# Second-GEMM matmuls of the FFN, issued three tiles later

### What is the reference?

```python
h = jnp.einsum('bsd,df->bsf', x, w1) + b1      # 1024 -> 4096
h = float2fix(h, MANT_BITS)                    # round to multiples of 2^-8
h = pwlin_gelu_basic(h, MANT_BITS, MANT_BITS)  # GELU, linear between 33 points, rounded
h = float2fix(h, MANT_BITS)
out = jnp.einsum('bsf,fd->bsd', h, w2) + b2    # 4096 -> 1024
return float2fix(out, MANT_BITS)
```

### Which lines change?

The 4 matmuls of column half 0 become a function. In iteration `ft` it is called for tile `ft - 3`, and for the last three tiles after the loop. Their wait for `yt` goes with them. Operations, operands and counts are as before.

```diff
-                    wait("tensor", "cDV", dvq)
-                    for tt in range(4):
-                        off2 = 512 * (3 + tt)
-                        if ft == 0:
-                            wait_drain("tensor", ("o", tt))
-                        inc("tensor", "cPE", 1,
-                            lambda t, ft=ft, tt=tt, off2=off2:
-                            t.matmul(pf[:, off2:off2 + 512], yt[:, ft, 128 * tt:128 * (tt + 1)],
-                                     w2b[:, ft, 0:512],
-                                     start=(ft == 0), stop=False))
+
+                    def w2_sl0_partial(ftw):
+                        wait("tensor", "cDV", fill[("yt", ftw)])
+                        for tt in range(4):
+                            off2 = 512 * (3 + tt)
+                            if ftw == 0:
+                                wait_drain("tensor", ("o", tt))
+                            inc("tensor", "cPE", 1,
+                                lambda t, ftw=ftw, tt=tt, off2=off2:
+                                t.matmul(pf[:, off2:off2 + 512], yt[:, ftw, 128 * tt:128 * (tt + 1)],
+                                         w2b[:, ftw, 0:512],
+                                         start=(ftw == 0), stop=False))
+
+                    if ft >= 3:
+                        w2_sl0_partial(ft - 3)
+                for ftw in range(NF - 3, NF):
+                    w2_sl0_partial(ftw)
```

### What did one profiled run look like?

The page is one execution under the profiler, slowest core; times in us unless marked ns, Lnnn a source line. Parts: engine busy times, 40 slices in busy tenths (PEclk is TensorE's granted clock), DMA queues, the critical chain, the costliest instruction groups (busy, mean ns, idle before and its releaser), DMA issues.

```text
span 5585.5 us, 27625 instructions; the slowest of 8 cores (5548.0 to 5585.5 us)
## 1 busy us (share of the span) xinstructions
PE 2500.9 (45%) x8086; PEld 904.8 (16%) x8086; DVE 1696.3 (30%) x3204; ACT 680.3 (12%) x1097; POOL 116.2 (2%) x168
## 2 busy tenths in 40 slices
PE   1138776687651334333433433343343343334334
PEld 1013322233210111111111111111111111111111
DVE  0242203221131332333233233333323323332332
ACT  0110012000120110111011011111101101110110
POOL 0000011000120000000000000000000000000000
PEclk9769878778875666666666666666666666666666
DMA  9650004300055001000100100100010010001001
GB/s 110 129 124 16 1 0 144 67 15 1 16 167 97 0 0 51 2 0 13 41 0 0 53 0 0 34 19 0 0 53 0 0 34 19 0 0 57 0 0 42
DMA packets 195071, 182.29 MB, mean 33 GB/s; under 512 B 156390, under 2 KB 156518, under 8 KB 193386
## 3 DMA queue, kind: packets, MB, share of 16 engines
q1 hardware_dynamic: 170540, 105.03, 7.8%
q0 software_dynamic: 5952, 33.56, 4.6%
q10 hardware_dynamic: 18432, 41.95, 2.0%
HBM read 134.36 MB, written 58.72 MB: 35 GB/s over the span
## 4 chain that ended last, share of the span: by engine, by line
PE 41%; DVE 26%; ACT 10%; issue 6%; DMA 5%; another core or an unknown queue 5%; SPq 3%; DVEq 1%; POOL 1%; ACTq 0%; POOLq 0%
PE pf L803 14%; PE pf L866 8%; PE pf L485 4%; PE pf L883 4%; DMA ys<-fX 3%; PE pf L628 3%; PE pf L520 2%; PE pf L569 2%; DVE yt L855 2%; DVE hs0f L847 2%; DVE hs0f L844 2%; DVE hs0f L841 2%; ACT hs0f L813 2%; DVE hs1f L847 2%
## 5 line engine op out<-in xcount | busy, mean ns | idle before, releaser
L866 PE MATMUL pf<-w2b,yt 128*128 128x512 bf16 x1024 | 477.5, 621 | 2154.4 <-DVE yt L855 2154.4
L803 PE MATMUL pf<-z2cm,w1b 128*128 128x512 bf16 x2048 | 828.9, 577 | 117.6 <-DMA w2b<-w 117.6
L866 PEld LDWEIGHTS pf<-w2b,yt 128*128 128x128 bf16 x1024 | 111.9, 127 | 2472.0 <-issue 2471.6
L803 PEld LDWEIGHTS pf<-z2cm,w1b 128*128 128x128 bf16 x2048 | 291.2, 143 | 648.4 <-issue 622.3
L820 DVE CAST hs0i<-hs0f 128x512 int32<-128x512 f32 x128 | 54.6, 427 | 850.7 <-ACT hs0f L813 850.7
L883 PE MATMUL pf<-w2b,yt 128*128 128x512 bf16 x1024 | 248.5, 404 | 132.1 <-DVE fY1I L908 132.1
L813 ACT ACTIVATE hs0f<-pf,st_b1adj 128x512 f32<-128x512 f32 x128 | 88.0, 687 | 1675.5 <-PE pf L803 1158.6
L820 DVE CAST hs1i<-hs1f 128x512 int32<-128x512 f32 x128 | 54.6, 427 | 780.7 <-ACT hs1f L813 780.7
L485 PE MATMUL pf<-W1q,xcm 128*128 128x512 bf16 x1024 | 245.3, 395 | 48.0 <-DVE xcm L466 48.0
L813 ACT ACTIVATE hs1f<-pf,st_b1adj 128x512 f32<-128x512 f32 x128 | 88.0, 687 | 1122.5 <-PE pf L803 1122.5
L908 DVE CAST fY1I<-pf 128x512 int32<-128x512 f32 x64 | 44.3, 692 | 434.9 <-PE pf L892 255.6
(11 more groups left out here) (124 smaller groups left out, 2381.5 us busy)
## 6 DMA issues: line engine op xcount, KB each, us to landing
xst<-xs SPq DMA_DIRECT2D x64, 512.0 KB, 3.6
x1b<-x1scr SPq DMA_DIRECT2D x64, 512.0 KB, 3.8
x1scr<-x1t ACTq DMA_DIRECT2D x32, 512.0 KB, 3.9
ys<-fX ACTq DMA_DIRECT2D x64, 256.0 KB, 3.5
x16scr<-xs POOLq DMA_DIRECT2D x2, 4096.0 KB, 62.8
z2scr<-z2t ACTq DMA_DIRECT2D x32, 256.0 KB, 2.2
w1b<-w POOLq DMA_DIRECT2D x8, 1024.0 KB, 31.2
w2b<-w POOLq DMA_DIRECT2D x8, 1024.0 KB, 75.7
```

The costliest lines, as they stand in the source:

```text
L803: t.matmul(pf[:, off:off + 512], w1b[:, j, 128 * ft:128 * (ft + 1)], z2cm[:, j, :], start=(j == 0), stop=(j == ND - 1)))
L866: t.matmul(pf[:, off2:off2 + 512], yt[:, ft, 128 * tt:128 * (tt + 1)], w2b[:, ft, 0:512], start=(ft == 0), stop=False))
```

### What were the times without the change?

| what | value |
|---|---|
| time before, median of 2 runs | 5573.64 us (5561.29 to 5586.0) |
| the profiled execution's own time | 5587.15 us |
| its span, slowest core | 5585.5 us |
| PE, DVE, ACT busy | 2500.9, 1696.3, 680.3 us |
| mean granted TensorE clock, core 7 | 0.689 |

### What happened to the run time?

New time over old: 0.7191, so faster.

| | before | after |
|---|---|---|
| median, measured together | 5578.21 us (10 runs) | 4013.72 us (11 runs) |
| ratio, 95% interval | | 0.7191 (0.7165 to 0.7217) |
| span of core 2 in the profiled execution | 5548.0 us | 4006.0 us |
| granted clock of core 2, mean | 0.697 | 0.770 |

The kernel became 28% faster: 1564 us by the medians, 1542 us on core 2, which was the slowest core in the profiled execution after the change. Some executions of either kernel run slower on one half of the chip, at a lower granted clock; the ratios, here and in the experiments, leave them out and the medians do not.

The account below looks back on a forecast made before the run. The prediction took TensorE's wait for each tile's chain as the loop's cost before, and the chain as its bound after. Saving 12.8 - 6.9 = 5.9 us over 256 tiles, 5574 - 1510 = 4064 us; predicted 4060, range 3980 to 4170.

Parts of the forecast that it names:

- The tile's cost before: Feed-forward loop before the change: 12.8 us a tile, the mean from 30.4 tiles in a 390 us quiet window.
- The tile's cost after: Feed-forward loop after the change: 6.9 us a tile, the chain's 6.8 us turn on VectorE plus 0.1 us between instructions.
- The count of tiles: Feed-forward loop: the saving of 5.9 us a tile was taken for 256 tiles, making 1510 us.
- The chunk ends: Between chunks: evictions and second passes stay unchanged; awaiting the last three yt tiles costs no more than before.
- Finds the yt tile of three iterations ago ready.: TensorE in the changed loop: computes the next hidden tiles during the chain and finds the older yt ready; no separate size.
- The clock: Second passes: a busier TensorE may be granted more or less than about 0.67; this set the range 3980 to 4170 us.
- The strongest way to no gain: Loop: ScalarE's order makes each activation wait for fresh matmuls; 12.8 us a tile, about 5570 us; within 2%: 0.02.

### Why was the prediction right?

The measured 4013.72 us lie within the predicted 3980 to 4170 us, 46 us below the predicted 4060.

**The main cause, shown.** Before the change TensorE waited for the chain of every tile (the ScalarE and VectorE instructions between the two GEMMs) before it began the next one, so a tile cost the matmuls plus the chain, 12.91 us on average. After it the matmuls run beside the chain, and a tile costs 6.73 us, the chain's turn on VectorE with its one wait for ScalarE. 6.18 us over the 248 steps inside the chunks make 1533 of core 2's 1542 us. Three runs show it. With half of the hidden matmuls left out, the old order became 340 us shorter on core 2 and the new order not at all (4013.1 against 4013.7 us). With one VectorE instruction of 0.69 us left out of the chain, the new order became 198 us shorter on core 2.

**The tile's cost before.** The prediction took 12.8 us from one quiet window. All steps average 12.91 us, because tiles of 13.24 us (TensorE at the half clock) stand beside others of 12.0 to 12.9 us. Worth 0.11 x 256 = 28 us.

**The tile's cost after.** The prediction took 6.9 us: the chain from the cast's start to the end of the write of yt, 6.8 us, and 0.1 us between instructions. That is the term that was mis-sized. The next tile's cast does not start 0.1 us after the write of yt ends but 0.09 us before. In the trace after the change the write starts at 2484.69 and lasts 0.43 us, the cast starts at 2485.03. The cast needs nothing of the write, and its own input has long been ready. The turn is 6.37 + 0.34 = 6.71 us. Some steps of 7.06 us lift the mean to 6.73. Worth 0.17 x 256 = 44 us.

**The count of tiles.** The prediction multiplied the saving by all 256 tiles. But at each chunk's end the last tiles are still awaited, and the next chunk's first tile has nothing to run beside, so only 31 steps of a chunk become shorter, 248 in all. Eight times 6.18 us, 49 us, were counted too much.

**The chunk ends.** The prediction left the evictions and the second passes as they are. The steps between chunks became 14 us shorter on core 2. At each of the seven chunk ends the first eviction had waited for its load of `x1b` (in one of them 3.42 us) and no longer did, because the transfers ahead of that load now begin 21 us instead of 7 us before the last write of yt. The trace shows this; no run took it alone.

On core 2 the sum is 1510 + 28 + 44 - 49 + 14 = 1547 us, and 1542 were measured. The mechanism was right; that the total came so close is in part luck, since the tile that costs more before and less after, 72 us, was set off against the count, 49 us.

**"Finds the yt tile of three iterations ago ready."** The prediction said this of TensorE after the change. It was wrong, and harmless. TensorE's waits for yt before the moved matmuls (L868) on core 2 after the change, in all, times, and the longest:

```profile
PE pf L868 <- DVE yt L855: 711.7, 252, 5.7
```

TensorE still waited for yt before 252 of the 256 groups of 4 matmuls, 2.8 us each. It is the faster side of the loop, so it runs ahead until it meets the three-tile limit, and then waits for just that tile. What changed is that the chains go on meanwhile, with hidden tiles in store. What is left of the idle time costs nothing: with half of the hidden matmuls left out TensorE waited 896 us here instead of 712, and the time was the same.

**The depth of three.** The prediction did not ask for it. With one tile of delay in place of three the steps inside the chunks are 6.73 us as well and the ratio is 0.7201 against 0.7191. For the loop one tile suffices, though at the half clock with only 0.2 us to spare or none. Between the chunks it does not bring all: the seven steps took 530 to 548 us on the eight cores, against 525 to 530 with three tiles, for the transfers for the next chunk start later and the first evictions wait for `x1b` again.

**The clock.** The range was laid around it, for the second passes. They kept 403 ns a matmul against 404. In the loop the granted clock rose from 0.63 to 0.74 while TensorE's wait for yt fell from 8.4 to 2.8 us a tile. The clock is not a source of the gain: with half of the hidden matmuls gone core 2 was granted 0.720 instead of 0.770 on average and took 4011.2 against 4006.0 us. In the slow tiles with one tile of delay the weight loads stood 0.427 us apart, the half clock of 1.2 GHz for 512 columns (eight steps in a row from 2472.13 to 2475.55). The Trainium skill, "TensorE: Matmul & The Clock Gate", section "Wait — 56ns, not 53.3ns?", gives 426.7 ns for that case; the trace agrees.

**The strongest way to no gain** was that ScalarE's order keeps the chains apart, each activation waiting for fresh matmuls. It does not: after the change the next tile's activation started right behind the GELUs, 3.5 us before the cast that reads it.

Open: the steps of 7.06 us were not followed, nor why the waits for `x1b`, 22 us in all on core 2, brought only 14.

### What carries over to other kernels?

Where an in-order engine waits on the result of a long chain before it issues the independent work that feeds the next chain, put the dependent work one tile later. What the loop then costs is read beforehand: the longest turn of one engine in the chain, start to start, as long as the other engine's work fits beside it. A feeding engine that still waits in every tile after such a change is no sign of failure; to learn what sets the loop, take work out of one side and look at whether the time moves. More depth than the fit needs bought nothing inside the loop, beyond 2.9 us from the activation's end to the cast in place of 0.36. At the ends of the loop it did buy something, some 10 us here, because work that waits for the loop's last producer starts earlier; look there as well before the depth is chosen.

### What did the runs show of the hardware?

On VectorE the distance from one instruction's start to the next depends on whether the next waits for it. Two instructions of 0.43 us, the second reading the first's output behind a semaphore, started 0.60 us apart (the chain's last two, L851 to L855). The cast behind L855, of another tile, started 0.34 to 0.35 us after it, before its end. Within one tile it is the same: of the two maskings of 0.49 and 0.48 us (L823, L826) the second, which needs nothing of the first, started 0.41 us after it, and L830, which reads the second's output, 0.58 us after that. The Trainium skill, "VectorE: DVE Perf Modes", section "The DRAIN you can't avoid", reports for eight chained copies that a semaphore after each costs nothing extra; here the pair with the wait stood 0.25 us farther apart than the pair without one, though they are different operations and no run took one wait alone away.

TensorE's granted clock moved with the work that TensorE had even where the total time did not move. With half of the hidden matmuls left out in the new order it stood at 0.65 in a 190 us stretch of the loop of the slowest core (0.63 on core 2), against 0.74 on core 2 with all:

```profile
2310.00:2500.00 190.00, 94.33 (x223) 27.81 (x222) 129.01 (x255) 50.84 (x84) 0.00 (x0) 0.65 0.00 0
```
